# ALiBi attention: a 128-row array per head, or two heads in its 64-row halves

### What is the reference?

```python
qkv = (x @ Wqkv + bqkv).reshape(B, L, 3, n_heads, head_dim)
q, k, v = (qkv[:, :, 0], qkv[:, :, 1], qkv[:, :, 2])
scores = jnp.einsum('bqhd,bkhd->bhqk', q, k) / math.sqrt(head_dim)
pos = jnp.arange(L)
bias = -jnp.abs(pos[None, :] - pos[:, None]).astype(jnp.float32)
scores = scores + slopes[None, :, None, None] * bias[None, None]
probs = jax.nn.softmax(scores, axis=-1)
out = jnp.einsum('bhqk,bkhd->bqhd', probs, v).reshape(B, L, D)
return out @ Wout + bout
```

### What does the change do?

The contraction of a head is packed into 64 rows, so that two heads (e = 0, 1) lie in the lower and upper half of the partitions, with one matmul each. For the maxima 32 rows of bias (16 that choose a block of 32 queries, 16 linear in it) and 16 of Q and K are used; VectorE reduces the two heads' 1024 columns by one `tensor_reduce` and has no bias table. For the scores, 16 rows of bias and maximum and 48 of hi and lo parts are used. A quad has 8 units of two heads' maxima and 8 of two heads' scores, and the exponential takes 1024 columns at a time. `ps_mx` has the two banks of one unit; `ps_sc` has four banks, two units. The correction at the diagonal is now by 64-row halves of an identity, four matmuls of 256 columns and four of 128 in each of 4 units of a quad. The bias of the Q and K projections moves from VectorE to ScalarE, and the hi part from ScalarE to GpSimd. The rows of the maxima and the diagonal tables are built on VectorE at the start from small arrays.

```diff
+MROW = 12
+RB = 16
+UNITS = 2 * KT
+SUB = 32
...
-    ps_sc = ctx.enter_context(nc.psum_tensor("ps_sc", [P, RING, L], F32))
-    ps_mx = ctx.enter_context(nc.psum_tensor("ps_mx", [P, RING, L], F32))
+    ps_sc = ctx.enter_context(nc.psum_tensor("ps_sc", [P, 4, L], F32))
+    ps_mx = ctx.enter_context(nc.psum_tensor("ps_mx", [P, 2, L], F32))
...
+        def max_stack_loads(b, q, first):
+            if not first:
+                sp.wait_ge(mx_done, UNITS * (NQ * (b - 1) + q + 1))
+                sp.sem_inc(stack_is_free, 1)
+            sp.wait_ge(hi_done, 4 * b + 2 * (q // 2) + 2)
+            for e in range(2):
+                from_source(qm, e, SUB, q, qkhi, 0).then_inc(mstack_in[q], 16)
+                from_source(km, e, SUB, q, qkhi, 1).then_inc(mstack_in[q], 16)
+
+        def stack_loads(b, q, first):
+            if not first:
+                sp.wait_ge(scores_done, UNITS * (NQ * (b - 1) + q + 1))
+                sp.sem_inc(stack_is_free, 1)
+            sp.wait_ge(lo_done, 4 * b + 2 * (q // 2) + 2)
+            for e in range(2):
+                for row, src, w in ((0, qkhi, 0), (1, qklo, 0), (2, qkhi, 0), (0, qkhi, 1), (1, qkhi, 1), (2, qklo, 1)):
+                    from_source((qs, ks)[w], e, RB + HD * row, q, src, w).then_inc(stack_in[q], 16)
...
+        def split(b, w, first):
+
             n = 4 * b + w
+            pool.wait_ge(free["qk"], n + 1)
+            if not first:
+                for q in (2 * (w // 2), 2 * (w // 2) + 1):
+                    pool.wait_ge(mstack_in[q], 64 * b)
+                    pool.wait_ge(stack_in[q], 192 * b)
+            pool.sem_inc(split_may_run, 1)
+            pool.tensor_copy(qkhi[:, w, :], q32[:, w % 2, :]).then_inc(hi_done, 1)
             pool.wait_ge(hi_done, n + 1)
-            pool.tensor_tensor(qklo[:, w, :], q32[:, w % 2, :], qkhi[:, w, :], ALU.subtract).then_inc(lo_done, 1)
...
-                m = pe.matmul(ps_o[VW * j:VW * j + VW, :].rearrange("p (f c) -> p f c", f=2), v[:, kt, QUAD * q + j, :], p,
-                              start=kt == 0, stop=kt == KT - 1)
+                m = pe.matmul(ps_o[VW * j:VW * j + VW, :].rearrange("p (f c) -> p f c", f=2), v[:, kt, QUAD * q + j, :],
+                              probs[:, kt, :, HALF * j:HALF * j + HALF], start=kt == 0, stop=kt == KT - 1)
             m.then_inc(pv_done, 1)
 
         def scores(b, q, u, first):
 
-            kt, pr = u // 2, u % 2
+            kt, f = u // 2, u % 2
             if u == 0:
-                pe.wait_ge(mrow_in[q], 16 * b + 16)
-            for f in range(2):
-                bank = ps_sc[:, ring_bank(q, 2 * u + f), :].rearrange("p (s c) -> p s c", s=2)
-                wait_ring(pe, exp_done, b, q, 2 * u + f, first)
-                for s in range(2):
-                    h = QUAD * q + 2 * pr + s
-                    m = pe.matmul(bank[:, s, :], ks[0:SROWS, h, P * kt:P * kt + P], qs[0:SROWS, h, HALF * f:HALF * f + HALF],
-                                  start=s == 0, stop=f != kt // 2, skip_group_check=True)
-                if f == kt // 2:
-                    h = QUAD * q + 2 * pr
-                    for part in range(2):
-                        m = pe.matmul(bank[:, :, P * (kt % 2):P * (kt % 2) + P], ident_r[:, :], near[:, part, h:h + 2, :],
-                                      start=False, stop=part == 1, skip_group_check=True)
-                m.then_inc(scores_done, 1)
+                pe.wait_ge(mrow_in[q], 32 * b + 32)
+                pe.wait_ge(stack_in[q], 192 * b + 192)
+            if not (first and q == 0 and u < 2):
+                pe.wait_ge(exp_done, unit(b, q, u) - 1)
+            bank = [ps_sc[:, 2 * f + e, :].rearrange("p (j c) -> p j c", j=2) for e in range(2)]
+            on_diagonal = f == kt // 2
+            for jj in range(2):
+                for e in range(2):
+                    m = pe.matmul(bank[e][:, jj, :], ks[side(e):side(e) + 64, 2 * q + jj, P * kt:P * kt + P],
+                                  qs[side(e):side(e) + 64, 2 * q + jj, HALF * f:HALF * f + HALF],
+                                  start=jj == 0, stop=not on_diagonal, skip_group_check=True)
+            if on_diagonal:
+                cols = slice(P * (kt % 2), P * (kt % 2) + P)
+                for half in range(2):
+                    for e in range(2):
+                        pe.matmul(bank[e][:, :, cols], pick_half[side(e):side(e) + 64, half, :],
+                                  near_hi[side(e):side(e) + 64, q, kt // 2, half, :, :],
+                                  start=False, stop=False, skip_group_check=True)
+                for half in range(2):
+                    for e in range(2):
+                        m = pe.matmul(bank[e][:, 1, cols], pick_half[side(e):side(e) + 64, half, :],
+                                      near_lo[side(e):side(e) + 64, q, kt // 2, half, :],
+                                      start=False, stop=half == 1, skip_group_check=True)
+            m.then_inc(scores_done, 1)
 
         def maxima(b, q, i, first):
 
             if i == 0:
-                pe.wait_ge(stack_in[q], 96 * b + 96)
-            wait_ring(pe, mx_done, b, q, i, first)
-            h, qt = QUAD * q + i // KT, i % KT
-            pe.matmul(ps_mx[:, ring_bank(q, i), :], qs[0:PAD, h, P * qt:P * qt + P], ks[0:PAD, h, :],
-                      start=True, stop=True).then_inc(mx_ready, 1)
+                pe.wait_ge(mstack_in[q], 64 * b + 64)
+            if not (first and q == 0 and i == 0):
+                pe.wait_ge(mx_done, unit(b, q, i))
+            jj, qt = i // KT, i % KT
+            for e in range(2):
+                m = pe.matmul(ps_mx[:, e, :], qm[side(e):side(e) + SUB + HD, 2 * q + jj, P * qt:P * qt + P],
+                              km[side(e):side(e) + SUB + HD, 2 * q + jj, :], start=True, stop=True)
+            m.then_inc(mx_ready, 1)
 
...
-                for u in range(2 * KT):
+                for u in range(UNITS):
+                    if q < 2 or not last:
+                        maxima(b if q < 2 else b + 1, (q + 2) % NQ, u, False)
                     scores(b, q, u, first)
...
+        def qk_copy(arg, n):
+
+            act.wait_ge(full["qk"], n + 1)
+            if not (isinstance(n, int) and n < 2):
+                act.wait_ge(lo_done, n - 1)
+            act.activation(q32[:, arg % 2, :], ps_job[:, :], ACT.Identity, bias=bqs[:, arg:arg + 1],
+                           scale=HD ** -0.5 if arg % 2 == 0 else 1.0).then_inc(free["qk"], 1)
...
-                for u in range(2 * KT):
-                    for f in range(2):
-                        act.wait_ge(scores_done, PER_QUAD * (NQ * b + q) + 2 * u + f + 1)
-                        if f == 0 and not (first and q == 0):
-                            act.wait_ge(pv_done, KT * (NQ * b + q - 1) + u // 2 + 1)
-                        act.activation(probs[:, u, L * f:L * f + L], ps_sc[:, ring_bank(q, 2 * u + f), :],
-                                       ACT.Exp).then_inc(exp_done, 1)
+                for u in range(UNITS):
+                    kt, f = u // 2, u % 2
+                    act.wait_ge(scores_done, unit(b, q, u) + 1)
+                    if f == 0 and not (first and q == 0):
+                        act.wait_ge(pv_done, KT * (NQ * b + q - 1) + kt + 1)
+                    act.activation(probs[:, kt, f, :], ps_sc[:, 2 * f:2 * f + 2, :].rearrange("p a b -> p (a b)"),
+                                   ACT.Exp).then_inc(exp_done, 1)
...
         def row_max(b, q, i, first):
-            n = 16 * (NQ * b + q) + i
-            h, qt = QUAD * q + i // KT, i % KT
-            dve.wait_ge(mx_ready, n + 1)
+            jj, qt = i // KT, i % KT
+            dve.wait_ge(mx_ready, unit(b, q, i) + 1)
             if i == 0 and not (first and q < 2):
                 dve.wait_ge(full["mt"], NQ * b + q - 1)
-            if not (first and q == 0 and i < 2):
-                dve.wait_ge(mx_done, n - 1)
-            dve.sem_inc(row_max_may_run, 1)
-            off = P * (KT - 1 - qt)
-            dve.tensor_tensor_reduce(biased[:, i % 2, :], ps_mx[:, ring_bank(q, i), :], table[:, h, off:off + L], 1.0, -3.0e38,
-                                     ALU.add, ALU.max, mx[:, q % 2, i:i + 1]).then_inc(mx_done, 1)
-
-        dve.memset(qs[0:PAD, :, :].bitcast(F32), 0.0).then_inc(cleared, 1)
-        dve.memset(v[:, :, :, :], 1.0)
+            dve.tensor_reduce(mx[:, q % 2, :].rearrange("p (e c) -> p e c", e=2)[:, :, KT * jj + qt], ps_mx[:, :, :],
+                              AX.X, ALU.max, negate=True).then_inc(mx_done, 1)
...
+        for h in range(2 * NQ):
+            m = dve.tensor_scalar(km[:, h, :], mrows[:, 1, :], slope[:, h:h + 1], None, ALU.mult)
+        m.then_inc(mrows_done, 1)
+        dve.tensor_copy(qm[:, :, :], mrows[:, 0:1, :].to_broadcast((P, 2 * NQ, L))).then_inc(mrows_done, 1)
...
+        for q in range(NQ):
+            for jj in range(2):
```

(170 more changed lines are left out.)

115 lines of the change are left out of this document (43 added, 72 removed).

### Where does the old version spend its time?

One profiled execution on the slowest core, in us unless ns is written; L12 is line 12 of the kernel. 1 busy time (PEld: TensorE's weight loads), 2 busy tenths in 40 slices (PEclk: granted clock), 3 DMA queues, 4 the chain that ended last, 5 costly groups with the idle time before them and its releaser, 6 DMA issues. The chain is left out here.

```text
span 1474.5 us, 25893 instructions
## 1 busy us (share of the span) xinstructions
PE 1307.2 (89%) x7220; PEld 943.8 (64%) x7221; DVE 808.9 (55%) x2427; ACT 593.6 (40%) x1153; POOL 284.1 (19%) x239
## 2 busy tenths in 40 slices
PE   4499999999999999955999999868499999999885
PEld 3266666666666666635888888646366666666553
DVE  4467676767666667506777778554222222222477
ACT  1055555555555555622333322222133333333353
POOL 4010101010102020014111111017720000000375
PEclk9589999999999999977999999979899999999998
DMA  9814443434343433147111100037411212121364
GB/s 222 107 23 76 73 83 65 88 65 87 66 86 66 90 61 76 48 133 288 44 61 55 43 14 15 15 112 258 140 53 61 65 60 68 60 68 60 95 183 139
DMA packets 81455, 127.95 MB, mean 87 GB/s; under 512 B 10718, under 2 KB 59598, under 8 KB 80606
## 3 DMA queue, kind: packets, MB, share of 16 engines
q1 hardware_dynamic: 70656, 84.18, 25.6%
q0 software_dynamic: 10752, 43.20, 9.4%
HBM read 62.06 MB, written 39.85 MB: 69 GB/s over the span
## 5 line engine op out<-in xcount | busy, mean ns | idle before, releaser
L513 DVE CUSTOM_DVE_ANT_0 biased<-ps_mx,table 128x512 f16<-128x512 f32 x512 | 337.9, 687 | 194.5 <-PE ps_mx L359 192.1
L450 ACT ACTIVATE probs<-ps_sc 128x512 f32<-128x512 f32 x512 | 279.0, 601 | 277.2 <-PE ps_sc L349 168.9
L359 PE MATMUL ps_mx<-ks,qs 96*128 96x512 f32 x512 | 209.6, 447 | 26.2 <-DMA ks<-qkhi 24.2
L1501 PE MATMUL ps_up<-expert_w,xT 128*128 (+1 forms) x416 | 200.3, 604 | 13.8 <-ACT xT L1557 13.8
L1517 PE MATMUL ps_y<-expert_w,hT 128*128 (+1 forms) x832 | 202.3, 387 | 3.3 <-ACT hT L1569 3.3
L344 PE MATMUL ps_sc<-qs,ks 113*128 113x256 f32 x1024 | 187.4, 285 | 0.0
L344 PEld LDWEIGHTS ps_sc<-qs,ks 113*128 113x128 f32 x1024 | 167.4, 191 | 20.7 <-ACT probs L450 4.6
L1517 PEld LDWEIGHTS ps_y<-expert_w,hT 128*128 128x128 f32 x832 | 153.8, 195 | 21.6 <-ACT hT L1569 3.8
L1653 DVE TENSOR_TENSOR pre<-ps_up,b 128x512 f32<-128x512 f32 x104 | 71.9, 691 | 148.8 <-PE ps_up L1501 146.3
L359 PEld LDWEIGHTS ps_mx<-ks,qs 96*128 96x128 f32 x512 | 95.8, 197 | 88.1 <-DVE mx L513 58.5
L330 PE MATMUL ps_o<-probs,v 128*32 128x512 f32 x1024 | 136.2, 604 | 2.2 <-ACT oT L435 1.1
(11 more groups left out here) (219 smaller groups left out, 1808.4 us busy)
## 6 DMA issues: line engine op xcount, KB each, us to landing
slots_scratch<-zeros POOLq DMA_DIRECT2D x8, 1152.0 KB, 5.6
xrow<-slots_scratch SPq DMA_DIRECT2D x72, 128.0 KB, 2.1
routed_scratch<-yrow SPq DMA_DIRECT2D x72, 128.0 KB, 1.7
qs<-qkhi SPq DMA_DIRECT2D x64, 128.0 KB, 3.8
ks<-qkhi SPq DMA_DIRECT2D x64, 128.0 KB, 5.3
expert_w<-in_rw_dram POOLq DMA_DIRECT2D x2, 4096.0 KB, 18.9
xin<-in_x_dram SPq DMA_DIRECT2D x8, 512.0 KB, 5.5
qs<-qklo SPq DMA_DIRECT2D x32, 128.0 KB, 4.2
```

Of the source, the lines that this page charges most:

```text
L359: pe.matmul(ps_mx[:, ring_bank(q, i), :], qs[0:PAD, h, P * qt:P * qt + P], ks[0:PAD, h, :], start=True, stop=True).then_inc(mx_ready, 1)
L450: act.activation(probs[:, u, L * f:L * f + L], ps_sc[:, ring_bank(q, 2 * u + f), :], ACT.Exp).then_inc(exp_done, 1)
L513: dve.tensor_tensor_reduce(biased[:, i % 2, :], ps_mx[:, ring_bank(q, i), :], table[:, h, off:off + L], 1.0, -3.0e38, ALU.add, ALU.max, mx ...
L1501: m = pe.matmul(ps_up[:, par, :], xT[:, k, :], w1[:, e, k, :], start=k == 0, stop=k == KC - 1)
```

### How long did it take before?

| | |
|---|---|
| median of 3 executions | 1480.09 us (1472.74 to 1480.1) |
| span of the profiled execution (profiled by itself) | 1474.5 us |
| TensorE (PE) busy | 1307.2 us, 89% |
| VectorE (DVE) busy | 808.9 us, 55% |
| ScalarE (ACT) busy | 593.6 us, 40% |
| GpSimd (POOL) busy | 284.1 us, 19% |
| mean granted TensorE clock | 0.950 of full |

### Faster or slower?

New time over old: 1.0191, so slower.

The changed kernel takes 1505.65 us (median of 4 runs, 1498.68 to 1510.31), the kernel before 1478.34 us (median of 4, 1472.74 to 1480.1): a ratio of 1.0191, 95% interval 1.0159 to 1.0223. It is slower by 1.9%.

A forecast was written before the change was run, and what follows sets the result against it. It took TensorE to bound the attention phase; 30 quads with maxima at +0.9 us each (+27 us), the last two some 3 us shorter each and an even start gave 1500 us, range 1445 to 1565.

The forecast's parts named there:

- main step: Attention phase: paired heads about halve TensorE's time for scores and maxima, but the lost ring makes a round trip 8 times a quad.
- the 30 quads with maxima: Attention quads that take row maxima: each was to go from 17.7 to 18.6 us, 0.9 us more, +27 us.
- the last two: The last two quads, without maxima: shorter by some 3 us each.
- the start: The time before the attention quads: taken as about even.
- round trip: A unit's maxima matmul, reduction and release before the next unit's matmuls: 2.1 us, 8 times, 16.8 us a quad.
- The halves run at once: Array halves on two heads' matmuls: assumed parallel; if not, odd steps near 2.7 us, quad about 20 us, towards 1550 us.
- The length of a quad: A quad with maxima: 16.8 us of round trips and 1.8 us for the rest, 18.6 us against 17.7 us before.
- The part from matmul to reduction: First part of the round trip, maxima's matmul to reduction's start: 0.71 us, with some 0.1 us for the second head.
- What lies beyond the round trip: Odd steps where a pv meets a projection, output transpose or diagonal matmuls: estimated 1.8 us a quad.
- strongest way to the other side: Round trip 1.85 us by a reduction nearer 1 us: quad 16.6 us, about 1445 us; faster by over 0.5% had chance 0.35.

### Why was the prediction right, and where it was not?

The prediction was 1500 us, slower, and 1505.65 us were measured. Its main step held: the change cuts TensorE's time for scores and maxima (their matmuls' busy time between 200 and 600 us fell from 15.3 to 10.2 us a quad), but gives up the ring of three banks for the maxima, so that TensorE and VectorE must take turns at one pair of banks, and this costs more than the halves gain. Its terms were less good than its sum: it added 27 us for the 30 quads with maxima, took 6 us off for the last two and nothing for the start, +21 us. The two profiles have +23.1, -1.6 and +7.7 us there, and +0.9 us in the later layers, +30.1 us in all.

**The main cause of the slowdown is that round trip.** Each unit's maxima matmuls must wait until VectorE has reduced the unit before, and the loop of matmul, reduction and release is 1.83 us, the floor of every step. In the changed kernel TensorE waited 81.8 us for it between 92 and 630 us. With TensorE's instructions untouched and only the reduction's read cut to every second column, the light step fell to 1.29 us and the time to 1475.45 us, level with the kernel before; with every eighth column it fell to 1452.15 us; and with x loaded earlier besides, to 1420.61 us, 4% under the kernel before. These kernels leave out part of the maximum, so they show what the wait costs and no kernel to use. The cost lies in the steps without `pv`, projection or row transposes: 98 of them fell from 1.92 to 1.13 us with both of these edits, 78 us in all, while the steps with a `pv` alone took 1.97 us without the edits and 2.05 us with them. That it is the taking of turns and not VectorE's load was shown by reducing each head's bank by itself, with the second head's matmul behind the scores: VectorE then had 1.37 us of reductions a unit in place of 1.22 us, and the time fell to 1486.35 us.

**The halves run at once: right.** Four matmuls of 64 rows and 256 columns took 0.24 us to issue, as two of 113 or 128 rows had. The Trainium skill, "TensorEngine Tiling (Array Packing)", section "Key Properties", says that tiles work independently and may run in parallel, and this trace agrees, with the 0.24 us. Its section "PSUM Bottleneck" warns that tiling speeds up TensorE but not the emptying of PSUM, and this case agrees too: the reduction of a unit's 1024 columns took 1.22 us, as a read of 1024 columns had before (1.225 us).

**The length of a quad: right as a sum (18.6 us forecast, 18.7 us measured), wrong in both terms.** The round trip was put at 2.1 us and is 1.83 us. The part from matmul to reduction was read from one row of the trace, 0.71 us, with 0.1 us added for the second head; it is 0.55 us with both heads. What lies beyond the round trip was put at 1.8 us a quad without being summed, and is 18.7 - 8 x 1.83 = 4.1 us: the steps with a `pv` and a projection take 3.76 us on average, those with a `pv` and output transposes 2.71 us. The two misses have opposite signs and happen to cancel, so that the sum came out is luck. Had the first been right alone, the forecast would have been faster than the kernel before, as its own strongest way to the other side said: 1.85 us and 1.8 us beyond, some 1445 us. The 1.85 us came true, though not by the shorter reduction that was its reason (the reduction took 1.22 us); the 1.8 us did not.

**The start, taken as even: wrong.** The first scores come 7.7 us later. The start takes the maxima of two quads with hardly anything else for TensorE to do, and so pays the same round trip 16 times, 2.12 us each at a granted clock of 0.50; the kernel before took a row maximum every 0.61 us there. With the maxima by head the start was 8.6 us shorter, with the read of every second column 8.3 us.

**The last two quads, put at 3 us less each: too much.** They are 1.6 us shorter together.

**Not foreseen: the load of x.** It now comes so late that the x transposes wait for it, 9.7 us of TensorE in six rows. Moved a row ahead, it shortened the stretch by 9.5 us in the profile; the 4.5 us in the medians are not clear of the noise. It comes late because twelve stack loads stand ahead of it in its queue in place of six: it is issued 8.2 us behind the first of them, 4.4 us in the kernel before.

### What carries over to other kernels?

When a change cuts the work of the engine that sets the pace, count the buffers of what it feeds: here a producer and a consumer with a single buffer took turns, and the step was their sum (0.55, 1.23 and 0.05 us), however fast the producer was. Such a floor is paid at the light steps, and time saved at a light step can't be carried to a heavy one; sum the steps one by one, those of the start too. Price a wait by the idle time of the matmuls, not of the weight loads, which start to wait while matmuls are still running, and expect the next wait to take part of the gain.

### What did the runs show of the hardware?

- A strided read of PSUM cost no more than its count: 512 columns at every second place took 691 ns, 128 at every eighth 291 ns, against 685 ns for 512 in a row and 1224 ns for 1024.
- In the kernel whose maximum reads every eighth column TensorE stood 2.4 us for x and had 1.72 us of work in those 5 us; the granted clock was 0.52 for the next 5 us, the 1.2 GHz level, and a step of the same instructions took 3.48 us there in place of 2.66 us. So such a wait, 2.7 us a row (16.1 us in six), cost more than itself: taking it away by the early load was worth 31.5 us. With the waits for the maxima in place the load was worth 4.5 us, not clear of the noise; there the waits for x were shorter (9.7 us in six) and the clock stayed at 1.00 behind five of them.
